# Writing out the engine loops of a four-stage attention kernel

## What was changed

`iterations` writes out every unit of every stage on every engine. Unit numbers are then always Python integers, so every wait, address and count is a constant, and waits on SyncE take the plain form of `wait_sp`. The order of the work on each engine, the tiles and the transfers stay as they are.

```diff
 def iterations(nc, eng, n, before, after, body):
 
-
-
-    assert n % 2 == 0
-    first = 1
-    last = max(n // 2 - (before + 1) // 2, first)
-    for t in range(-before, 2 * first):
-        body(Unit(t // 2, t % 2))
-    if last > first:
-        with nc.Fori(first, last, engines=[eng.engine], hint_back_edge=True, head_slot={eng.engine: 0}) as k:
-            body(Unit(k, 0))
-            body(Unit(k, 1))
-    for t in range(2 * last, n + after):
+    for t in range(-before, n + after):
         body(Unit(t // 2, t % 2))
```

## What the kernel has to compute

```python
def _L0_xattn_ref(q, k, mask, wq, wk, wv, gamma, beta):      # H = 8
    qh, kh, vh = _gconv(q, wq), _gconv(k, wk), _gconv(k, wv)  # grouped, kernel 3
    ...
    att = softmax(einsum('bhdl,bhdm->bhlm', qh, kh) / sqrt(H) - 1e9 * mask)
    x = einsum('bhlm,bhdm->blhd', att, vh) + swapaxes(q)
    return layernorm(x)

def _L1_xattn_ref(x, enc_output, look_ahead_mask, padding_mask, ...):   # 16 heads
    out1 = _layernorm(x + _mha(x, x, x, look_ahead_mask, ...), ln1_g, ln1_b)
    out2 = _layernorm(out1 + _mha(enc_output, enc_output, out1, padding_mask, ...), ln2_g, ln2_b)
    return _layernorm(out2 + relu(out2 @ ffn_w1 + ffn_b1) @ ffn_w2 + ffn_b2, ln3_g, ln3_b)
```

## Baseline

| | before |
|---|---|
| median of 3 runs | 4573.58 us (4569.62 to 4580.57) |
| profiled execution | 4582.88 us, span 4581.0 us |
| mean granted clock of TensorE | 0.974 |
| instructions in the profile | 150820 |
| busy share PE / DVE / ACT / POOL | 91% / 80% / 69% / 67% |
| PE busy, L0, 500 to 1000 us | 461.62 of 500 us |
| PE busy, mha1, 1900 to 2700 us | 734.33 of 800 us |
| PE busy, mha2, 2900 to 3700 us | 746.75 of 800 us |
| PE busy, ffn, 3900 to 4500 us | 600.00 of 600 us |
| mha1, starts of the same matmul (L786) in three units | 2207.33, 2239.80, 2272.27 us |
| mha2, starts of the same transpose (L869) in three units | 3213.03, 3243.84, 3274.57 us |

### One profiled run, no edit

One profiled execution on the slowest core, in us unless ns is written; L12 is line 12 of the kernel. 1 busy time (PEld: TensorE's weight loads), 2 busy tenths in 40 slices (PEclk: granted clock), 3 DMA queues, 4 the chain that ended last, 5 costly groups with the idle time before them and its releaser, 6 DMA issues. The chain is left out here.

```text
span 4581.0 us, 150820 instructions
## 1 busy us (share of the span) xinstructions
PE 4153.1 (91%) x46088; PEld 3391.1 (74%) x46088; DVE 3654.6 (80%) x13903; ACT 3140.4 (69%) x6279; POOL 3059.7 (67%) x4630
## 2 busy tenths in 40 slices
PE   7999999999999869999999985999999997999999
PEld 5777777777777647777777764778777776999998
DVE  7888999989999858888888884777777775666666
ACT  5777777777777747777777774777777775445443
POOL 4767777777777636777777763777777773555555
PEclk9999999999999979999999997999999998999999
DMA  5444444444444435555656654676766663222221
GB/s 135 115 114 115 120 115 117 119 116 119 118 116 120 111 91 143 158 160 153 167 148 162 160 142 120 181 192 188 194 189 192 191 175 93 70 73 75 71 69 51
DMA packets 1082437, 601.98 MB, mean 131 GB/s; under 512 B 64664, under 2 KB 1082056, under 8 KB 1082312
## 3 DMA queue, kind: packets, MB, share of 16 engines
q1 hardware_dynamic: 1071896, 595.70, 47.4%
q10 hardware_dynamic: 10416, 4.80, 0.4%
HBM read 175.66 MB, written 117.54 MB: 64 GB/s over the span
## 5 line engine op out<-in xcount | busy, mean ns | idle before, releaser
L1087 DVE CUSTOM_DVE_ANT_0 l_junk<-l_bank,mask 128x256 bf16<-128x256 f32 x2048 | 776.0, 416 | 54.6 <-PE l_bank L786 34.8
L947 ACT ACTIVATE mha_probs<-mha_bank 128x512 f32<-128x512 f32 x1024 | 601.7, 598 | 216.8 <-DVE mha_bank L1102 107.0
L947 ACT ACTIVATE l_probs<-l_bank 128x512 f32<-128x512 f32 x1024 | 600.1, 593 | 143.8 <-DVE l_bank L1102 132.4
L1102 DVE TENSOR_TENSOR l_bank<-l_bank,mask0t 128x512 f32<-128x512 f32 x832 | 575.3, 692 | 38.9 <-PE l_bank L818 30.2
L1087 DVE CUSTOM_DVE_ANT_0 mha_junk<-mha_bank,mask 128x128 bf16<-128x128 f32 x2048 | 465.3, 285 | 48.7 <-PE mha_bank L786 48.4
L786 PE MATMUL mha_bank<-mha_stack 96*128 96x128 bf16 (+1 forms) x4096 | 372.5, 221 | 69.4 <-DVE mha_max_parts L1087 49.2
L818 PE MATMUL l_bank<-l_stack 99*128 99x128 bf16 x4096 | 404.6, 221 | 30.6 <-issue 12.2
L818 PE MATMUL mha_bank<-mha_stack 99*128 99x128 bf16 (+1 forms) x4096 | 402.1, 223 | 25.6 <-DMA mha_stack<-mha_max_rows 22.8
L1456 ACT ACTIVATE ffn_hidden<-ffn_h,ffn_b_s 128x512 f32<-128x512 f32 x256 | 176.8, 691 | 355.3 <-PE ffn_h L1403 337.0
L786 PE MATMUL l_bank<-l_stack 96*128 96x256 bf16 x2048 | 376.6, 275 | 36.2 <-DVE l_max_parts L1087 27.8
L1416 PEld LDWEIGHTS ffn_o<-ffn_w_parts,ffn_hidden_parts 128*128 128x128 f32 x3072 | 384.9, 191 | 14.9 <-DVE ffn_w_parts L1527 3.5
(11 more groups left out here) (192 smaller groups left out, 11293.2 us busy)
## 6 DMA issues: line engine op xcount, KB each, us to landing
mha_stack<-mha_parts SPq DMA_DIRECT2D x1536, 128.0 KB, 2.7
l_stack<-l_parts SPq DMA_DIRECT2D x1024, 64.0 KB
l_stack<-l_parts SPq DMA_DIRECT2D x256, 128.0 KB
cols_o<-mha_y_t SPq DMA_DIRECT2D x128, 256.0 KB, 2.9
l_x_pad<-in_x SPq DMA_DIRECT2D x64, 256.0 KB, 3.0
l_c_pad<-in_ctx SPq DMA_DIRECT2D x64, 256.0 KB, 3.2
l_resid<-in_x_t SPq DMA_DIRECT2D x64, 256.0 KB, 2.9
cols_x<-l_y SPq DMA_DIRECT2D x64, 256.0 KB, 2.3
```

The source lines that it names most:

```text
L947: nc.scalar.activation(probs[:, i % RING, :], tbank[i % 2][:, :], ACT.Exp).then_inc(att_exp, 1)
L1087: ins = nc.vector.tensor_tensor_reduce(out=junk[:, i % 2, cols], in0=sbank[i % 2][:, cols], in1=mask, scale=1.0, scalar=LOWEST, op0=ALU.ad ...
L1102: nc.vector.tensor_tensor(bank_, bank_, mask.unsqueeze(1).to_broadcast([P, 4, P]), ALU.add).then_inc(att_masked, 1)
```

## A guess before measuring

TensorE was taken to bound every stage. Returning loop stops of 7.5 us in L0 and 9 us at loop ends, together about 16 us, were to bring 4573.6 to 4557 us, range 4515 to 4610 us.

## Measured

The kernel needs nearly the same time, 0.36% less.

The changed kernel takes 4559.07 us (median of 6 runs, 4553.64 to 4562.95) beside 4576.56 us for the kernel before (median of 6 runs): ratio 0.9964, 95% interval 0.9951 to 0.9976. The profiled execution took 4555.99 us.

A forecast was written before the change was run, and what follows sets the result against it.

The forecast's parts named there:

- The stops in L0: L0, TensorE: 30 stops, one in two units, 12.2 us together; 0.25 us x 30 = 7.5 us come back.
- Computed waits cost nothing in mha2: mha1 and mha2: successive units start at even distances, so back edges and computed waits cost nothing there.
- The one-off stops at the loops' ends: TensorE and VectorE entering or leaving loops: single stops of about 3 us, three on the path, 9 us gained.
- The code is fetched ahead: All engines: code grows from 125 to 640 packets, 7.6 MB, run strictly in order, so it can be fetched ahead.
- The rival: Fetches queue behind data, above all in mha2; 3 us stops at every tenth additional packet: 4712 us; slower given 0.27.

The follow-up runs named there:

- the second pair: The kernel before and the changed kernel, unaltered, each traced once more, one run each on the same chip: 4596.13 and 4570.9 us.

## Afterwards

### Why the prediction was right on the time, and where its steps failed

The prediction was 4557 us, and 4559.07 us was measured. Of its steps, two failed and two held; the time came out, partly by luck, because what it missed went in both directions.

**The main cause.** The largest single gain, about 12 us, is that TensorE's clock no longer falls in the first passes of L0, the first of the four stages. In the kernel before, TensorE stopped for 0.4 us at the end of each loop pass, and at seven of the first passes the clock then went to 1.2 GHz for a loss of 1.71 us each; the first 16 units took 407.6 us and take 395.5 us now. With everything written out except TensorE's program in L0 the low clock returned and the kernel was slower than before, ratio 1.0039; with TensorE alone written out it was 0.9922. In the four traces that keep TensorE's loop in L0 the clock fell there at 7, 7, 30 and 27 passes, in the four without it at none. The second gain, 8.8 us in one pair of traces and 10.5 us in the other, is VectorE's in mha2. In the changed kernel a part of both is lost again in mha1.

The Trainium skill, page "TensorE: Matmul & The Clock Gate", section "What's actually happening", says that the clock passes at 1.2 or 2.4 GHz according to how busy the engine has been of late. The trace agrees: the granted clock was 0.50 from 202 to 204 us, right after waits of 0.80 and 0.33 us and the stop of 0.41 us.

**The stops in L0 (failed).** The prediction took the stop at the loop's end, 12.2 us in 30 times, and the difference of 0.25 us between odd and even units, as 7.5 us to come back. In units 16 to 60, where the clock was full before and after, the time went from 1088.4 to 1089.2 us. The stop stood in place of other waits. TensorE's waits over 21 passes there, before (484.2 to 1523.8 us) and after (472 to 1510 us), in us in total, times, longest:

```profile
PE l_bank L869 <- ACT l_z L995: 14.7, 42, 0.4
...
PE l_bank L818 <- issue: 8.3, 21, 0.4
PE l_bank L818 <- ACT l_probs L947: 4.4, 21, 0.2
```

```profile
PE l_bank L858 <- ACT l_z L984: 19.2, 42, 0.7
...
PE l_bank L807 <- ACT l_probs L936: 8.8, 41, 0.5
```

The stop's 8.3 us are gone, and two waits on ScalarE have grown by 8.9 us (another, for the attention heads, shrank from 32.6 to 29.7 us). With TensorE alone written out the first of them did not grow, and units 16 to 60 took 1085.1 us beside 1088.3 us in the trace of before from the same chip: there 3.2 us came back. Why the other engines' constants take this away again is not shown. The stop's real price lay in the clock behind it, in a part of L0 that the prediction did not look at: two units took 51.1 us between 99 and 410 us, and 49.5 us later on.

**Computed waits cost nothing in mha2 (failed).** The prediction argued that units of equal length show no cost. Equal length excludes a cost once in two units, not one in each unit. In mha2 VectorE runs a reduction directly behind a small operation; with values from a register the reduction began 0.30 us after that operation's start, with constants 0.15 us. Up to unit 28, where a single stop of VectorE stands that belongs to the next step, mha2's units went from 831.2 to 825.4 us, 0.2 us a unit. With VectorE alone written out they took 826.1 us, with all written out but VectorE 831.7 us. So a term that the prediction put at nothing was worth 5.8 us.

**The one-off stops at the loops' ends (held, roughly).** Three stops on the path were estimated at 9 us in sum, and three can be seen before the change, of 3.03, 2.14 and 2.93 us. From unit 60 of L0 to unit 1 of mha1, where L0's loops end, the time fell from 198.4 to 191.3 us, and from 198.7 to 189.3 us in the second pair. (In the first pair 5.1 us of this are less low clock, in the second none.) Two of the stops lie there. TensorE stands for 3.03 us, and the clock falls behind it (the granted clock is 0.50 from 1598 to 1600 us); 22 us later VectorE stands for 2.14 us, TensorE waits 2.56 us for it, and its next matmuls run at low clock (TensorE's timeline, VectorE's, then TensorE's):

```profile
1597.60 0.58 PE L786 MATMUL l_bank<-l_stack 96*128 96x256 bf16 x2 [3.03 <-issue]
```

```profile
1619.85 0.42 DVE L1087 CUSTOM_DVE_ANT_0 l_junk<-l_bank,mask 128x256 bf16<-128x256 f32 x1 [2.14 <-issue]
```

```profile
1620.34 0.39 PE L786 MATMUL l_bank<-l_stack 96*128 96x256 bf16 x2 [2.56 <-DVE l_max_parts L1087]
...
1621.36 1.89 PE L832 MATMUL l_bank<-l_probs,l_vals 128*17 128x128 f32 x32
```

The third is VectorE's stop of 2.93 us in unit 28 of mha2, for which TensorE waits 2.77 us. That unit took 33.4 us and takes 30.4 us, 35.4 and 30.6 us in the second pair; wherever VectorE keeps its loop it is that long, and wherever VectorE is written out it is not. With the stretch at L0's end this makes 10.1 us in the first pair and 14.2 us in the second.

**The code is fetched ahead (held).** 640 packets and 7.6 MB were expected, 656 packets and 8.40 MB came, and no matmul of TensorE waits for issue any more, neither in mha2, where the DMA engines are 70% busy, nor elsewhere. The rival, a stop of 3 us at every tenth packet and 4712 us, did not come about. The Trainium skill, page "Runtime: NRT & Kernel Launch", section "Instruction fetch mechanics", says that the sequencer fetches the next page while it runs the current one, mostly hidden. The trace agrees, with its 656 packets and no such stop of TensorE's matmuls.

**What was not foreseen.** mha1 became longer: units 1 to 29 took 942.9 us and take 947.5 us, and 960.9 us in a second trace beside 942.4 us. In all eight traces what is left after the low clock is taken off is 908 to 914 us, so the difference is low clock: 34 us with all loops, 27 us with TensorE alone written out, 41 us with VectorE alone, 37 to 48 us with all written out. With all written out but VectorE it was 47.7 us, so it does not need VectorE's constants. With all written out but TensorE's program in L0 it was 56 us, though mha1's own programs are then those of the changed kernel: they alone do not settle it. Which engine brings it, or whether it depends on the moment at which mha1 starts, stays open. It was not tried. Nor is it settled why the low clock in L0 ended by itself after seven passes before the change, and held on through nearly all passes when VectorE alone, or all but TensorE, was written out.

The sum, from the first pair of traces: 2.2 at the start, 12.1 in L0's first units, 0.8 lost in its later ones, 7.1 at its end, 4.6 lost in mha1, 1.2 behind it, 8.8 in mha2 and 1.3 at its end make 27 us, the difference of the two profiled spans. The medians differ by 17.5 us: the profiled execution before, 4582.88 us, lies above all six of its runs, and the one after, 4555.99 us, near the lower end of its six. That the forecast met the medians within 3 us is therefore luck in part: 7.5 us that it counted did not come back in that way, 12 us through the clock and 5.8 us inside mha2's units were not in its sum, and mha1 took back 4.6 us in one pair and 18.5 us in the other.

### What to carry to other kernels

A short stop of the busiest engine can be free in itself and still cost several times its length through the clock: compare the duration of the same matmul behind the stop with its duration elsewhere, over the whole stage, before pricing the stop by its own length. Units of even length say nothing about a cost that every unit bears; look for it where an engine runs two operations back to back. Writing out loops one engine at a time shows which of them matters: here TensorE alone gained at least as much (0.9922) as all five (0.9964, in a comparison of its own). That it gained more is not shown: on the same chip the changed kernel has one run, 4570.9 us, and TensorE alone has six, from 4554.3 to 4571.11 us.

### What the runs showed of the hardware beyond that

The low clock can repeat itself: once it has fallen at the end of a pass, the pass takes 51.2 us in place of 49.5 us, and the next fall comes at the same place, 51.2 us later. With VectorE alone written out this went on for all passes from 100 to 1585 us. The passes of the loops brought no code again: one of the two instruction queues moved 0.92 MB before the change and 6.06 MB after it, although the same 46,088 matmuls were run. The written-out program has fewer instructions in the profile, 131241 in place of 150820.
